# The fused front of a five-layer kernel: single-tile steps, a place of its own for each step of linear attention and router, four row slots, row deviation on ScalarE and VectorE

## The chip, the cores and the metric

The kernel runs on one core of a Trainium2 chip. The metric is device time in microseconds from one launch, the median of three runs. Beside it stands one profiled execution, whose trace gives every instruction's start and duration. Names used below: PE is TensorE (its weight loads are PEld), ACT is ScalarE, DVE is VectorE, POOL is GpSimd, SP is the sync engine that issues most DMAs.

## The reference

`x` is (16, 256, 128) float32, so 4096 rows of 128. Five residual layers follow each other:

```
x = x + 0.5 * net(layernorm(x))            # three matmuls with +-1 weights: 256->512->512->128, relu between
x = x + linear_attention(layernorm(x))     # q, k, v = relu(...), 32 heads of 4, out = (vk q) / (sum + 1e-15), projection, bias
x = x + 0.5 * net(layernorm(x))
x = x + 0.5 * experts(layernorm(x))        # 8 experts, top 2 by a router, softmax weights, gelu
x = x + attention_with_past(layernorm(x))  # 16 heads, two past states, gate
x = x + 0.5 * experts(layernorm(x))
layernorm: (x - mean) / sqrt(var + 1e-5) over the 128 columns
net:       h = relu(s0 * [x, -x] @ k0) * 2; h = relu(s1 * h @ k1) * 2; s2 * h @ k2
router:    top2 of x @ Wr + br
```

## The kernel before

`x` stays in SBUF as 32 tiles of 128 rows. Four tiles are a chunk (`CT`), so there are 8 chunks (`NCH`). The **front** is everything up to the router of the first expert layer. It makes 16 **passes** of the net over chunks: passes 0 to 7 (`A_AT`) are the first net, passes 8 to 15 (`B_AT`) the second one on the same chunks. Beside the A passes runs linear attention, beside the B passes the router with the scatter of rows to a DRAM list sorted by expert. When the last row is scattered, the expert blocks start: SP loads the rows of a block (`xb`) and its weights.

One pass on PE is: `turn_x` (four transposes), `first` (8 matmuls of 512 columns), four `mid` of 8 matmuls each, `last` (8 matmuls), `turn_y` (four transposes). ACT takes the relu of each 512-column bank (`relu`, L335) as the high part, DVE the remainder (`relu_lo`, L465) as the low part, and PE multiplies both. `turn_x` needs `xn`, the normalised chunk, whose high and low part ACT (`xh`) and DVE (`xl`) make. After `turn_y` DVE adds the result to `x` (L495).

The order is written out once, in `front_order`, as a list `FRONT` of events, and each engine walks the same list and does its part of every event. Engines run in order, so an event's place in the list is its place in each engine's queue. A pass has five slots, 0 to 4: after `mid` 0 (and `turn_y` of the pass before), after `mid` 1, after `mid` 2, after `mid` 3 and after `first` of the next pass. In the kernel before, the side work sits at fixed (step, slot) pairs after its pass:

- linear attention of a chunk: `l_turn`, `l_kv`, `l_q`, `l_sum` two passes later, `l_num` (two halves) and `l_proj` three passes later. All ACT events share one PSUM bank, all DVE events another: PE waits until the event before has been read out. `l_num` gives numerator and denominator in full width (256 columns each), and DVE takes the reciprocal of 128x256 values.
- router: `g_turn`, `g_lg` (logits), `g_rank`, then `scatter`, 8 indirect DMAs of 128 rows issued by POOL.

POOL does the layer norms. `stat` is 13 small operations (with a `pow`, L387) for the row deviation, `xn` and `l_xn` four tiles each (L399), and `g_rows` writes every row twice (L445, one copy for each chosen expert) into one of two slots of `xrow2`, with the row number behind it (L447). These three stand directly behind `turn_y` or `turn_x` in POOL's queue:

```
        yield "turn_y", n, 0
        layer = 1 if n in A_AT else 3
        yield "bn", CHUNK_OF[n], layer
        yield "stat", CHUNK_OF[n], layer
        yield ("l_xn" if layer == 1 else "g_rows"), CHUNK_OF[n], 0
```

## Time and profile before

| | us |
|---|---|
| median of 3 runs (1775.77 to 1780.70) | 1777.93 |
| the profiled execution's own time | 1776.04 |
| its span, first to last instruction | 1774.2 |
| POOL's last scatter in the front starts, its first | 391.27 |
| first matmul of the expert blocks | 405.93 |

| engine | busy, us | share of the span |
|---|---|---|
| PE | 1429.4 | 81% |
| DVE | 1026.7 | 58% |
| ACT | 831.9 | 47% |
| POOL | 692.0 | 39% |

The shares are means over stages with different limits, and the change touches only the first 406 us. So the front is read pass by pass: the start of DVE's addition at L495 marks the end of each pass.

### The profile page before, as it was taken

Reading aid. Unit: us, or ns where it says so; the run is one execution under the profiler, and the core shown is the slowest. Engines: PE = TensorE matmul, PEld = TensorE weight load, DVE = VectorE, ACT = ScalarE, POOL = GpSimd, SP = SyncE. Lnnn points to the kernel's source line nnn. Section 1 sums busy time; section 2 is a strip of 40 time slices with the busy share of each in tenths; the row PEclk is TensorE's granted clock in tenths of the full one; section 3 lists DMA queues with packets and bytes.
Section 4 is the critical chain, followed back from the end, with each engine's and each line's share of the span. In section 5 each row is a group of like instructions: output and inputs, shape, how many; then the busy total and the mean of one; then the engine's idle time right before and its main releaser. Section 6 shows DMA issues by size and latency. Waiting matters only on the chain.

```text
span 1774.2 us, 32744 instructions
## 1 busy us (share of the span) xinstructions
PE 1429.4 (81%) x9906; PEld 1083.5 (61%) x9906; DVE 1026.7 (58%) x2701; ACT 831.9 (47%) x1417; POOL 692.0 (39%) x1275
## 2 busy tenths in 40 slices
PE   5999977527995368999999999999999884329991
PEld 4777765427995145666666666666666553319991
DVE  3676664331223655778777777887777774422224
ACT  3433322103553234667666666666666652105550
POOL 5887678863553122222211122222121001745551
PEclk9999998758998568999999999999999996559996
DMA  6600000006774301111111100111110000136774
GB/s 197 280 1 1 1 13 25 27 29 188 226 230 144 107 30 51 39 46 44 44 44 44 35 24 30 44 44 44 44 44 16 16 1 10 52 103 212 226 224 147
DMA packets 94846, 138.85 MB, mean 78 GB/s; under 512 B 13955, under 2 KB 71819, under 8 KB 92706
## 3 DMA queue, kind: packets, MB, share of 16 engines
q1 hardware_dynamic: 84050, 120.32, 21.5%
q0 software_dynamic: 9088, 16.88, 2.7%
q8 instruction: 46, 0.75, 0.2%
q10 hardware_dynamic: 1616, 0.53, 0.1%
q14 instruction: 46, 0.38, 0.1%
HBM read 88.71 MB, written 50.79 MB: 79 GB/s over the span
## 4 chain that ended last, share of the span: by engine, by line
PE 47%; DVE 6%; ACT 4%; issue 3%; DMA 3%; POOL 3%; SPq 0%; ACTq 0%; POOLq 0%; DVEq 0%
PE banks L1158 11%; PE banks L1173 11%; PE banks L1133 11%; PE banks L663 4%; PE banks L673 4%; POOL sorted L595 3%; ACT work L1268 3%; PE banks L1180 2%; DVE x L861 2%; PE banks L1139 2%; DVE m_rec L1394 1%; PE banks L1198 1%; DMA shared<-mixed 1%; DVE m_own L1394 1%; ACT q_rec L1263 1%
## 5 line engine op out<-in xcount | busy, mean ns | idle before, releaser
L1268 ACT ACTIVATE work<-banks 128x1024 f32<-128x1024 f32 x384 | 377.7, 1024 | 99.6 <-PE banks L1158 98.7
L1394 DVE TENSOR_REDUCE m_rec<-banks 128x2 fp32r<-128x512 f32 x512 | 335.0, 684 | 74.3 <-PE banks L1133 73.2
L1363 POOL TENSOR_SCALAR parts<-shared,headmask 96x256 fp32r<-96x256 f32 x256 | 117.5, 475 | 463.5 <-PE banks L1139 346.0
L706 ACT ACTIVATE work<-banks,work 128x256 f32<-128x256 f32 x312 | 147.7, 473 | 203.2 <-PE banks L663 203.2
L1133 PE MATMUL banks<-wide,q_rec 96*128 96x512 f32 x512 | 227.9, 453 | 5.3 <-DVE m_rec L1394 4.6
L602 POOL DMA_INDIRECT mixed<-shared,row_index x156 | 153.3, 983 | 168.2 <-DVE shared L836 140.6
L1394 DVE TENSOR_REDUCE m_own<-banks 128x2 fp32r<-128x512 f32 x256 | 170.0, 686 | 49.2 <-PE banks L1133 48.7
L673 PEld LDWEIGHTS banks<-work 128*128 128x128 f32 x1248 | 187.6, 192 | 15.8
L663 PE MATMUL banks<-xn,work 128*128 128x256 f32 x624 | 189.2, 388 | 0.0
L673 PE MATMUL banks<-work 128*128 128x128 f32 x1248 | 188.7, 275 | 0.0
L1158 PE MATMUL banks<-q_rec,wide 128*128 128x256 f32 x1024 | 176.7, 295 | 10.4 <-ACT q_rec L1263 6.5
L1158 PEld LDWEIGHTS banks<-q_rec,wide 128*128 128x128 f32 x1024 | 152.4, 191 | 38.5 <-ACT q_rec L1263 17.3
L823 DVE COPY xn<-banks 128x256 f32<-128x256 f32 x78 | 33.1, 425 | 227.8 <-PE banks L654 227.8
L465 DVE SCALAR_TENSOR_TENSOR parts<-banks,parts 128x512 fp32r<-128x512 f32 x128 | 83.9, 687 | 121.4 <-ACT parts L335 120.3
L1173 PE MATMUL banks<-work,v_rec 128*32 128x256 f32 x2048 | 140.9, 387 | 6.5 <-ACT pvs L1249 6.5
L1133 PEld LDWEIGHTS banks<-wide,q_rec 96*128 96x128 f32 x512 | 95.8, 189 | 66.0 <-DVE m_rec L1394 51.0
L1133 PE MATMUL banks<-parts,q_own 96*128 96x512 f32 x256 | 109.2, 457 | 19.2 <-POOL q_own L1360 9.6
L335 ACT ACTIVATE parts<-banks 128x512 fp32r<-128x512 f32 x128 | 71.6, 603 | 99.9 <-PE banks L261 89.7
L260 PE MATMUL banks<-parts,k 128*128 128x512 f32 x256 | 111.5, 436 | 0.0
L261 PE MATMUL banks<-parts,k 128*128 128x512 f32 x256 | 106.2, 415 | 0.0
L663 PEld LDWEIGHTS banks<-xn,work 128*128 128x128 f32 x624 | 98.2, 197 | 1.5
L1158 PE MATMUL banks<-q_own,parts 128*128 128x256 f32 x512 | 92.5, 306 | 4.7 <-ACT work L1268 2.7
(252 smaller groups left out, 2403.4 us busy)
## 6 DMA issues: line engine op xcount, KB each, us to landing
work<-in_experts SPq DMA_DIRECT2D x78, 578.0 KB, 4.0
sorted<-shared SPq DMA_DIRECT2D x16, 1032.0 KB, 17.0
xb<-sorted SPq DMA_DIRECT2D x78, 129.0 KB
shared<-mixed SPq DMA_DIRECT2D x16, 512.0 KB, 3.9
shared<-draft_k SPq DMA_DIRECT2D x48, 128.0 KB, 2.6
shared<-draft_q SPq DMA_DIRECT2D x48, 128.0 KB, 2.6
shared<-draft_rq SPq DMA_DIRECT2D x48, 128.0 KB, 2.6
draft_k<-splits SPq DMA_DIRECT2D x16, 256.0 KB, 2.0
```

The lines of the kernel that those rows point to most:

```text
L260: pe.matmul(bank[:, e, :], w, b.h_hi[:, k, :], start=k == 0, stop=False)
L261: mm = pe.matmul(bank[:, e, :], w, b.h_lo[:, k, :], start=False, stop=k == HB - 1)
L602: nc.gpsimd.indirect_dma_start(b.mixed[:, :], bass.IndirectOffsetOnAxis(ap=b.row_index[:, n % DEPTH, h:h + 1], axis=0), b.yrow[:, n % DEPT ...
L663: pe.matmul(bank[:, m, 0:SLOTS], b.wb[:, n % DEPTH, P * m:P * m + P], b.bt[:, n % 2, :], start=True, stop=True).then_inc(s["z_full"], 1)
L673: mm = pe.matmul(bank[:, BLK_Y[n % 2], P * half:P * half + P], b.h[:, n % 2, k, P * half:P * half + P], b.wb[:, n % DEPTH, 512 + P * k:512 ...
L706: nc.scalar.activation(b.h[:, n % 2, m, :], bank[:, m, 0:SLOTS], ACT.Gelu, bias=b.wb[:, n % DEPTH, 1024 + m:1025 + m]).then_inc(s["z_gelu" ...
L1133: pe.matmul(out_s, lhs, rhs, start=True, stop=True).then_inc(s["s_full"], 1)
L1158: mm = pe.matmul(bank[:, st + n // 2, SEQ * (n % 2):SEQ * (n % 2) + SEQ], lhs, rhs, start=True, stop=True)
L1173: mm = pe.matmul(bank[32 * j:32 * j + 32, PV_BANK, 0:SEQ], val, b.p[:, first + j // 2, at:at + SEQ], start=t == 0, stop=t == BT - 1)
L1268: nc.scalar.activation(b.p[:, k.slot("unit", P_SLOTS), :].rearrange("p (a n) -> p a n", a=2), bank[:, st:st + 2, :], ACT.Exp, scale=SCALE) ...
L1363: ins = nc.gpsimd.tensor_scalar(b.k_own[0:QK, 4 * g + h, :], b.k_parts[:, g, 0:SEQ], b.headmask[0:QK, h:h + 1], 1.0, ALU.mult, ALU.mult)
L1394: nc.vector.reduce_max(cols[:, t, at:at + 2 * step:step], src.rearrange("p (a n) -> p a n", a=2), AX.X).then_inc(s["s_free"], 1)
```

## The change

1. Each step of linear attention and router has a slot number of its own, counted in slots from its pass (`LIN_AT`, `ROUTE_AT`; `LAST_ROUTES` for the last three passes). `l_sum` and `l_proj` no longer stand side by side, `l_proj` moves from step 3 to step 4, and the router's choice is split into `g_lg`, `g_pick`, `g_mark`.
2. `xn`, `l_xn` and `g_rows` are single-tile steps and move from POOL to ACT, as an activation with scale 1/deviation and bias -mean/deviation. The `k1` weights are made on ACT behind the first `xn`, no longer ahead of it.
3. DVE's `bn_aggr` (12 per A pass, 4 per B pass) gives mean and variance; `stat` on POOL falls from 13 to 8 operations. The rows' deviation (layer 3) leaves POOL: ACT takes a square root (`row_sd`), DVE five small operations (`row_rstd`).
4. Rows lie in four slots (`b.rows`), no longer two.
5. Linear attention: `kvm` holds 128+32 columns (one column per head for the denominator) where it had 256. The quotient is made row-wise (reciprocal of 64 values, no longer 256 per partition), and a new event `l_flip` transposes it back.

```diff
+LIN_AT = {"l_xn": (7, 10, 10, 10,), "bias": (11,), "l_turn": (12,), "l_kv": (13, 14,), "l_q": (15,), "l_sum": (16,), "l_num": (17, 18,), "l_flip": (21,), "l_proj": (24,)}
+ROUTE_AT = {"row_sd": (6,), "row_rstd": (7,), "g_rows": (8, 8, 9, 9,), "g_turn": (10,), "g_lg": (11,), "g_pick": (11,), "g_mark": (11,), "g_rank": (13,), "scatter": (13, 13,)}
...
+XN_AT = (-7, -5, -5, -4)
...
 def turn_y(n):
         yield "turn_y", n, 0
         layer = 1 if n in A_AT else 3
         yield "bn", CHUNK_OF[n], layer
-        yield "stat", CHUNK_OF[n], layer
-        yield ("l_xn" if layer == 1 else "g_rows"), CHUNK_OF[n], 0
+        if layer == 1:
+            yield "stat", CHUNK_OF[n], layer
...
 front_tensor:
-                    mm = pe.matmul(out[:, 256 * half:256 * half + 256], b.kv[:, t, 0:P], b.kv[:, t, P:3 * P],
+                    mm = pe.matmul(out[:, KVW * half:KVW * half + KVW], b.kv[:, t, 0:P], b.kv[:, t, P:P + KVW],
...
+        elif what == "l_flip":
+            pe.wait_ge(s["dve_free"], DVE_TURN["l_num", c, 1] + 1)
+            for t in range(CT):
+                mm = pe.transpose(out[:, P * t:P * t + P], b.ratio[:, t, :], b.ident[:, :])
+            mm.then_inc(s["act_full"], 1)
...
 front_scalar:
+    def normalised(out, t):
+        return nc.scalar.activation(out, b.x[:, t, :], ACT.Identity, bias=b.ln[:, 0, t:t + 1], scale=b.ln[:, 4, t:t + 1])
...
+        elif what == "row_sd":
+            tiles = slice(CT * c, CT * c + CT)
+            act.wait_ge(s["row_var"], c + 1)
+            nc.scalar.activation(b.ln[:, 2, tiles], b.ln[:, 1, tiles], ACT.Sqrt).then_inc(s["row_sd"], 1)
+        elif what == "g_rows":
+            if e == 0:
+                act.wait_ge(s["row_stat"], ROW_STATS * (c + 1))
...
+            ins = nc.scalar.activation(b.rows[c % RING][:, e, :, 0:C], b.x[:, t:t + 1, :].to_broadcast([P, 2, C]),
+                                       ACT.Identity, bias=b.ln[:, 0, t:t + 1], scale=b.ln[:, 4, t:t + 1])
...
 front_vector:
+            for t in range(CT * c, CT * c + CT):
+                nc.vector.bn_aggr(b.mv[:, t, :], b.bn[:, t, :]).then_inc(b.bn_done, 1)
...
+        elif what == "row_rstd":
...
+            v.wait_ge(s["row_sd"], c + 1)
+            nc.vector.reciprocal(r, sd).then_inc(done, 1)
+            v.wait_ge(done, n + 1)
+            nc.vector.scalar_tensor_tensor(t, whole, -0.5, r, ALU.mult, ALU.mult).then_inc(done, 1)
+            v.wait_ge(done, n + 2)
+            nc.vector.tensor_tensor(t, t, r, ALU.mult).then_inc(done, 1)
+            v.wait_ge(done, n + 3)
+            nc.vector.scalar_tensor_tensor(r, t, 1.5, r, ALU.add, ALU.mult).then_inc(done, 1)
+            v.wait_ge(done, n + 4)
+            nc.vector.scalar_tensor_tensor(shift, b.mv[:, tiles, 0], -1.0, r, ALU.mult, ALU.mult).then_inc(done, 1)
...
 Buffers:
-        b.xrow2 = shared[:, 0:2 * CT * 2 * ROW].rearrange("p (a j k f) -> p a j k f", a=2, j=CT, k=2)
+        b.rows = [place[:, at + n * CT * 2 * ROW:at + (n + 1) * CT * 2 * ROW].rearrange("p (j k f) -> p j k f", j=CT, k=2)
+                  for place, at in ((shared, 0), (work, 9 * CH)) for n in range(2)]
```

How the queues move is read best from the rows that each engine gets. First POOL in a B pass, before: L445 is `g_rows`, L447 the row numbers, L399 `xn`, L454 the scatter, L375 to L395 the 13 operations of `stat` for the next chunk's rows.

```order
L445 TENSOR_SCALAR shared<-x,ln 128x2x128 x4
L447 COPY shared<-own_rows 128x8
L399 TENSOR_SCALAR xn<-x,ln 128x128 x4
L454 DMA sorted<-shared,slot 32768x129 x8
L375 TENSOR_TENSOR ln<-bn 128x4
...
L387 TENSOR_TENSOR ln<-ln,half_power 128x4
```

The same place on POOL now (L490 is the row numbers, L499 the scatter; one B pass is the first two rows, the others are the passes behind it up to the end of the front):

```order
L490 COPY work<-own_rows 128x8
L499 DMA sorted<-work,slot 32768x129 x8
L490 COPY shared<-own_rows 128x8
L499 DMA sorted<-shared,slot 32768x129 x8
...
L499 DMA sorted<-work,slot 32768x129 x16
```

Only the row numbers and the scatter are left to POOL there, and nothing waits behind a scatter but the next one. ACT in one B pass, before (L335 relu, L362 the router's transposed rows, L344 `xh`, L352 the net's output):

```order
L335 ACTIVATE parts<-banks 128x512
L362 COPY work<-banks 128x512
L335 ACTIVATE parts<-banks 128x512 x2
L344 CAST xh<-banks 128x512
L335 ACTIVATE parts<-banks 128x512 x5
L352 ACTIVATE y<-banks,sc 128x512
```

ACT in one B pass now (L359 relu, L396 `row_sd`, L362 `xn`, L412 `xh`, L406 `g_rows`, L420 the net's output, L432 the router's rows):

```order
L396 ACTIVATE ln<-ln 128x4
L362 ACTIVATE xn<-x,ln 128x128
L359 ACTIVATE parts<-banks 128x512
L412 CAST xh<-banks 128x512
L359 ACTIVATE parts<-banks 128x512
L406 ACTIVATE work<-x,ln 128x2x128 x2
L362 ACTIVATE xn<-x,ln 128x128
L359 ACTIVATE parts<-banks 128x512 x4
L406 ACTIVATE work<-x,ln 128x2x128 x2
L420 ACTIVATE y<-banks,sc 128x512
L359 ACTIVATE parts<-banks 128x512
L432 COPY work<-banks 128x512
```

Nine steps have come in between the relus, one of them a square root whose input DVE makes. PE at the end of an A pass, before (L251/L252 `first`, L307 `l_proj`, L297 `l_sum`, L268 `last`):

```order
L251 MATMUL banks<-xh,k 128x512
L252 MATMUL banks<-xl,k 128x512
L307 MATMUL banks<-wp,work 128x128 x4
L297 MATMUL banks<-work 128x256 x4
L268 MATMUL banks<-parts,k 128x512
```

PE now (L331 `l_proj`, L302 `l_kv`, L284 `last`, L290 `turn_y`, L305 `l_q`, L276 `mid`, L326 `l_flip`, L313 `l_sum`):

```order
L331 MATMUL banks<-wp,work 128x128 x4
L302 MATMUL banks<-wkv,xT 128x256 x2
L284 MATMUL banks<-parts,k 128x512
...
L290 MATMUL banks<-ident,y 128x128 x4
L305 MATMUL banks<-xT,wq 128x512
L276 MATMUL banks<-parts,k 128x512
...
L326 MATMUL banks<-ident,work 128x128 x4
L313 MATMUL banks<-work 128x160 x4
```

`l_sum` has become narrower and is two stages of the net away from `l_proj`.

## Rows read from the trace of the kernel before

**Rows 1.** Busy time by stage: an A pass, a B pass, the tail after the last addition
```profile
core 0: us, PE busy (x) PEld busy (x) DVE busy (x) ACT busy (x) POOL busy (x), PEclk, DMA share, GB/s
115.93:137.01 21.08, 19.53 (x95) 15.92 (x95) 15.06 (x30) 7.89 (x14) 17.69 (x49) 1.00 0.00 1
...
260.20:282.70 22.50, 16.02 (x72) 12.96 (x72) 10.39 (x39) 6.32 (x11) 19.30 (x31) 0.85 0.08 25
...
366.50:401.30 34.80, 4.36 (x18) 3.85 (x18) 10.79 (x56) 2.10 (x3) 21.07 (x32) 0.52 0.08 25
```

**Rows 2.** Timeline, DVE: the addition L495 after passes 0, 1, 3, 9, 14, 15
```profile
41.12 0.68 DVE L495 TENSOR_TENSOR x<-x,banks 128x512 f32<-128x512 f32 x1
53.31 0.68 DVE L495 TENSOR_TENSOR x<-x,banks 128x512 f32<-128x512 f32 x1
...
95.41 0.68 DVE L495 TENSOR_TENSOR x<-x,banks 128x512 f32<-128x512 f32 x1
...
222.01 0.68 DVE L495 TENSOR_TENSOR x<-x,banks 128x512 f32<-128x512 f32 x1
...
328.03 0.68 DVE L495 TENSOR_TENSOR x<-x,banks 128x512 f32<-128x512 f32 x1
...
366.50 0.69 DVE L495 TENSOR_TENSOR x<-x,banks 128x512 f32<-128x512 f32 x1 [3.71 <-PE banks L274]
```

**Rows 3.** Timeline, POOL, one B pass: start, duration, instruction
```profile
277.96 0.22 POOL L375 TENSOR_TENSOR ln<-bn 128x4 f32<-128x4 f32 x1
...
282.21 4.85 POOL L445 TENSOR_SCALAR shared<-x,ln 128x256 f32<-128x256 f32 x4
...
290.48 1.12 POOL L454 DMA_INDIRECT sorted<-shared,slot  x1 [0.18 <-issue]
...
300.46 0.22 POOL L375 TENSOR_TENSOR ln<-bn 128x4 f32<-128x4 f32 x1
```

**Rows 4.** Timeline, PE, between two turn_y of B passes and later; idle time in brackets
```profile
243.86 0.60 PE L274 MATMUL banks<-ident,y 128*128 128x128 f32 x4
...
253.33 0.50 PE L251 MATMUL banks<-xh,k 128*128 128x512 f32 x1 [1.64 <-DVE xl L485]
...
259.40 0.60 PE L274 MATMUL banks<-ident,y 128*128 128x128 f32 x4
...
287.35 1.09 PE L312 MATMUL banks<-ident,shared 128*128 128x128 f32 x4 [4.84 <-POOL shared L447]
```

**Rows 5.** Timeline, PE, an A pass: l_sum behind l_proj
```profile
151.82 1.99 PE L297 MATMUL banks<-work 128*128 128x256 f32 x8 [1.55 <-DVE x L510]
```

**Rows 6.** Groups by line, ACT: count, busy us, mean ns
```profile
L335 ACT ACTIVATE parts<-banks 128x512 fp32r<-128x512 f32 x128 | 71.6, 603 | 99.9 <-PE banks L261 89.7 <-PE banks L252 9.9
...
L352 ACT ACTIVATE y<-banks,sc 128x512 f32<-128x512 f32 x16 | 11.0, 690 | 63.3 <-PE banks L269 63.3
...
L1249 ACT COPY pvs<-banks 128x256 f32<-128x256 f32 x8 | 3.0, 371 | 2.7 <-PE banks L1173 2.7
```

**Rows 7.** Groups by line, ACT: loading a function table
```profile
L706 ACT ACT_TABLE_LOAD x2 | 2.6, 1283 | 0.0
```

**Rows 8.** Groups by line, DVE in the front
```profile
L504 DVE RECIPROCAL work<-work 128x256 f32<-128x256 f32 x16 | 28.1, 1754 | 0.5
...
L523 DVE MAX8 top<-lg 128x8 f32<-128x8 f32 x32 | 3.0, 156 | 0.3
```

**Rows 9.** Timeline: the last chunk's router, its first scatter, the first expert block
```profile
382.27 1.09 PE L312 MATMUL banks<-ident,shared 128*128 128x128 f32 x4 [15.80 <-POOL shared L447]
...
391.27 1.12 POOL L454 DMA_INDIRECT sorted<-shared,slot  x1 [9.15 <-DVE slot L558]
...
405.93 0.69 PE L654 MATMUL banks<-ident,xb 128*128 128x128 f32 x2 [15.51 <-DMA xb<-sorted]
```

**Rows 10.** Timeline: the k1 weights on ACT, the first matmul of pass 0
```profile
11.23 2.09 ACT L1658 ACTIVATE k<-shared,sc 128x2048 fp32r<-128x2048 uint8 x1
...
22.14 0.79 PE L251 MATMUL banks<-xh,k 128*128 128x512 f32 x1 [1.40 <-DVE xl L485]
```

More of the change, by code:

```diff
@@ L34 @@
 NE = 8
+LH = 32
+KVW = C + LH
 NH = 16
@@ L153, in front_order @@
+XN_AT = (-7, -5, -5, -4)
+XN_STAT_AT = -10
+SPAN = 5
 def front_order():
     beside = {}
-    for c, a in enumerate(A_AT):
-        for step, slot, what, e in ((2, 0, "l_turn", 0), (2, 1, "l_kv", 0), (2, 2, "l_kv", 1), (2, 3, "l_q", 0),
-                                    (2, 4, "l_sum", 0), (3, 0, "l_num", 0), (3, 2, "l_num", 1), (3, 4, "l_proj", 0)):
-            beside.setdefault((a + step, slot), []).append((what, c, e))
-    for c, at in enumerate(B_AT):
-        late = {14: ((1, 2), (1, 3), (1, 4)), 15: ((1, 5), (1, 5), (1, 5)), 13: ((2, 0), (2, 1), (2, 2))}
-        for (step, slot), what in zip(late.get(at, ((2, 0), (2, 2), (2, 4))), ("g_turn", "g_lg", "g_rank")):
-            beside.setdefault((at + step, slot), []).append((what, c, 0))
@@ L165, in side, with put @@
-    def side(n, slot):
-        for what, c, e in beside.get((n, slot), []):
-            yield what, c, e
-            if what == "l_proj":
-                yield "bn", c, 2
-                yield "stat", c, 2
-            if what == "g_rank":
-                yield "scatter", c, 0
-    def ready(n):
-        if n < PASSES:
-            if n in A_AT:
-                yield "bn", CHUNK_OF[n], 0
-                yield "stat", CHUNK_OF[n], 0
-            yield "xn", n, 0
+    def put(at, slot, *event):
+        beside.setdefault(SPAN * at + slot, []).append(event)
@@ new lines, in front_order @@
+    for c, at in enumerate(A_AT):
+        for what, slots in LIN_AT.items():
+            for e, slot in enumerate(slots):
+                put(at, slot, what, c, e)
+        put(at, slot, "bn", c, 2)
+        put(at, slot, "stat", c, 2)
+    for c, at in enumerate(B_AT):
+        for what, slots in LAST_ROUTES.get(at, ROUTE_AT).items():
+            for e, slot in enumerate(slots):
+                put(at, slot, what, c, e)
+    for n in range(2, PASSES):
+        if n in A_AT:
+            put(n, XN_STAT_AT, "bn", CHUNK_OF[n], 0)
+            put(n, XN_STAT_AT, "stat", CHUNK_OF[n], 0)
+        for j, slot in enumerate(XN_AT):
+            put(n, slot, "xn", n, j)
@@ L181, in turn_y @@
+    def side(n, slot):
+        yield from beside.get(SPAN * n + slot, [])
     def turn_y(n):
@@ L184, in turn_y @@
         yield "bn", CHUNK_OF[n], layer
-        yield "stat", CHUNK_OF[n], layer
-        yield ("l_xn" if layer == 1 else "g_rows"), CHUNK_OF[n], 0
-    yield from ready(0)
+        if layer == 1:
+            yield "stat", CHUNK_OF[n], layer
+    for n in range(2):
+        yield "bn", CHUNK_OF[n], 0
+        yield "stat", CHUNK_OF[n], 0
+    for j in range(CT):
+        yield "xn", 0, j
     yield "turn_x", 0, 0
-    yield from ready(1)
+    for j in range(CT):
+        yield "xn", 1, j
     yield "first", 0, 0
@@ L212, in front_order @@
     yield from turn_y(PASSES - 1)
-    yield from side(PASSES, 5)
+    for when in sorted(beside):
+        if when >= SPAN * PASSES:
+            yield from beside[when]
 FRONT = list(front_order())
@@ L360, in front_scalar @@
             nc.scalar.activation(b.qT[:, :], src, ACT.Relu).then_inc(s["act_free"], 1)
+        elif what == "l_flip":
+            nc.scalar.copy(b.ratioT[:, :], src).then_inc(s["act_free"], 1)
         elif what == "g_turn":
@@ L404, in front_gpsimd @@
             stat(c, e)
-        elif what == "xn":
-            if c > 0:
-                pool.wait_ge(s["xt_full"], c)
-            for j in range(CT):
-                ins = normalised(b.xn[:, j, :], CT * CHUNK_OF[c] + j)
-            ins.then_inc(s["xn_ready"], 1)
+        elif what == "xn" and e == CT - 1:
             if c == 0:
@@ L424, in front_gpsimd @@
                 nc.gpsimd.memset(b.m_rec[:, :, :].bitcast(F32), 0.0).then_inc(b.fills, 1)
[L425 to L430 removed]
+        elif what == "bias":
             if c == 0:
@@ L435, in front_gpsimd @@
             nc.gpsimd.tensor_tensor(xs, xs, b.pb0[:, None, :].to_broadcast([P, CT, C]), ALU.add).then_inc(s["biased"], 1)
-        elif what == "g_rows":
+        elif what == "g_rows" and e == 0:
             if c == 0:
@@ L512, in front_vector @@
             choose(v, nc, b, m, c, src, s["dve_free"], DVE_TURN[what, c, e] + 1)
+        elif what == "g_pick":
+            pick(v, nc, b, m, c)
+        elif what == "g_mark":
+            mark(v, nc, b, m, c)
         elif what == "g_rank":
@@ L810, in moe_vector @@
             choose(v, nc, b, s, c, bank[:, MOE_LG, :], *s.at("lg_ready", c + 1))
+            pick(v, nc, b, s, c)
+            mark(v, nc, b, s, c)
             if c > 0:
```

176 lines of the change are left out of this document (104 added, 72 removed).

## The prediction
> **What bounds the kernel now.** I went from the table by stage to the ends of the passes, then to the queues. The chain that ended last is followed back only into the attention, so for the front it says nothing.
>
> In an A pass PE is busy 19.53 of 21.08 us at clock 1.00, in a B pass 16.02 of 22.50 at 0.85, and in the tail 4.36 of 34.80 [rows 1]. So the passes beside linear attention are bound by PE, those beside the router are not. The ends of the passes [rows 2] give the stretches that I sum over: 12.2 us for pass 1, which has no side work; 42.1 from the end of pass 1 to that of pass 3; 126.6 for the six passes 4 to 9; 106.0 for passes 10 to 14; 38.5 for pass 15. The tail, to the end of the last scatter, is 391.3 + 10.0 - 366.5 = 34.8 [rows 3, 9].
>
> POOL's queue shows why a B pass takes 22.5 us [rows 3]: 4.25 for `stat` (277.96 to 282.21), 8.3 for rows (4.85), row numbers and `xn` (3.1) to 290.48, 10.0 for eight scatters (to 300.46), and the next `stat` starts at once. PE waits for it: 4.84 us for the rows before `g_turn`, and 1.64 for `xl` at `first` [rows 4]. Where POOL is not yet late, two `turn_y` are 259.40 - 243.86 = 15.5 us apart with that one wait of 1.64 in between [rows 4]. So PE needs 13.9 us for a B pass. In an A pass the wait is one: `l_sum` behind `l_proj`, 1.55 us for the bank that DVE reads out [rows 5].
>
> **A passes.** `l_sum` and `l_num` go from 256 to 160 columns. One took at most 1.99 us [rows 5], so both save up to 2 x 1.99 x 3/8 = 1.5, and `l_flip` adds four transposes, 0.6 like `turn_y`'s [rows 4]. PE work: 19.53 - 0.9 = 18.6. The 1.55 goes, because two stages of the net now lie between the two steps. What is late next: `l_num`'s second half waits for DVE to have read the first. DVE has the relu remainder, `xl` and the first half ahead of it, and one `mid` to do it in. I put 0.4 there (bounds 0 and the 1.55 that goes). A pass: 19.0 against 21.1. DVE gets lighter where it matters: two reciprocals of 1.75 us [rows 8] become two of a quarter of the width (0.44 if time goes with width). Its busy time of about 15 us [rows 1] loses 2.6 and gains 12 `bn_aggr`. That operation is not in the trace. The nearest row, an operation on 8 values, is 156 ns [rows 8]; I take 0.1 to 0.28 each, so 1.2 to 3.4 us. DVE stays at 14 to 16 of 19.
>
> ACT gets eight single-tile steps. A 256-wide copy is 371 ns, a 512-wide relu 603, and a scale read per partition costs 690 - 603 = 87 [rows 6]. So 128 columns with scale and bias read are 255 + 2 x 87 = 430 ns, and eight are 3.4 us. On top of 7.89 busy and 0.6 for the flip's copy that makes about 12 of 19 us. They lie beside PE's matmuls; were ACT full, they would cost their 3.4 us.
>
> **B passes.** POOL keeps 10.0 for the scatter and 0.2 for row numbers, so it no longer bounds. PE's floor is 13.9. ACT: 6.32 [rows 1], 1.7 for `xn`, four rows of 256 columns at 371 + 174 = 545 ns, so 2.2, and a square root 0.2: 10.4. DVE: 10.39 [rows 1], plus 0.4 to 1.1 for `bn_aggr` and 1.2 for one addition and `row_rstd`'s five, at about the 0.16 of a small operation [rows 8] and a little for each chained start: 12 to 12.7. Nothing is full, but DVE is near, and the queues now hang on each other: `row_sd` needs DVE's variance, `row_rstd` needs ACT's root, `g_rows` needs `row_rstd`, and behind `g_rows` in ACT's queue stand the relus of `first`, then the net's output y. I followed one pass from `turn_y` at 0. Logits are read at 3.7, and choose, pick and mark (21 small operations, 2.9 us at the 0.14 to 0.16 of such) keep DVE to 7.1. The relu remainder and `xl` end at 8.3, just when PE wants `first`. `row_rstd` ends at 9.5, two tiles of rows and one of `xn` at 11.0, the four relus at 13.1, two more tiles at 14.1, y at 14.9. PE would have wanted y at 14.2. So the pass is 15.1 us. Bounds: 13.9, and 17.5 if both waits of a B pass seen now (1.64 and half of 4.84) came back as one of 3.6.
>
> The table loads: today's front needs one set. The new order has one more load, 1.28 us [rows 7], ahead of the first `row_sd`, and one for the softmax weights behind the last rows. The first lies in ACT's slack of pass 9, the second beside 20 us of scatter. Without that cover they cost 2.6.
>
> **Start.** `xn` of chunk 0 takes 1.7 on ACT where POOL took 3.1, and `stat` has five chained operations fewer, which is worth 1 us net of `bn_aggr`. But the 2.09 us of `k1` [rows 10] now stand ahead of `xh`, of which the transposes hide half. `first` starts 1.3 us earlier (bounds 0 and 2.6).
>
> **Passes 2 and 3.** Before, POOL is late there too, and all side work starts two slots earlier. Now 6.4 us of linear attention per chunk (18.6 - 12.2) begin at pass 2 with a third, and pass 3 has three quarters: 24.4 + 2.1 + 4.8 = 31.3 against 42.1.
>
> **Passes 10 to 14.** What was put off is paid here. Pass 10: 12.2 + 4.3 left of linear attention + 1.7 router + 0.4 = 18.6. Pass 11: 16.0. Three more at 15.1. Together 79.9 against 106.0.
>
> **Pass 15 and tail.** Before, 38.5 us: POOL's queue holds two scatters, `stat` and rows ahead of PE. Now 24 of the net's 48 matmuls (5.8, half of a pass of 12.2 less its transposes), side work 1.7, `last` 2.0, y and transposes 2.1: 11.6. The tail is POOL's again, since three scatters come late. The one for chunk 5 starts 2.8 before the last addition and ends at 7.3. The one for chunk 6 waits for its rank until 8.4 and ends at 18.4. The last chunk's slots are known at 15.5 (rows at 6; then the 9.0 us that lie between `g_turn` and the first scatter in [rows 9], plus chunk 6's share of DVE), so it follows directly and ends at 28.5. Then 4.7 us to the first expert matmul as now (401.3 to 405.93). Behind that no instruction is changed.
>
> **Sum**, savings: start 1.3; to pass 3 10.8; passes 4 to 9 6 x 2.1 = 12.6; passes 10 to 14 26.1; pass 15 26.9; tail 34.8 - 28.5 = 6.3. Together 84.0 us. Against the profiled execution's 1776.0 that is 1692. The median of the runs is 1.9 above that execution, so I predict 1694. A difference under 0.3%, 5 us, could not be told from none here.
>
> **Rivals.**
> *Waits nearly vanish* (B pass 14.0, A pass 18.7): 5 x 1.1 + 8 x 0.3 + some in the tail, 1685. For: ACT is under three quarters full. Against: the walk above shows y late.
> *ACT and DVE pace the B pass.* If `bn_aggr` or the semaphore hops are dearer and the pass is 17.5, that is 5 x 2.4 = 12; A passes at 20.3 add 8 x 1.3 = 10; a tail back at 34.8 adds 6. Together 1722. For: four hops between two engines in each pass. Against: neither is full.
> *The clock falls.* A B pass runs at 0.85 today [rows 1]. If waits of 1.2 us are enough to bring that back, PE needs 16.0 in place of 13.9, 2.1 x 5, and about 1705. Against: A passes wait 1.55 us in one piece at clock 1.00 [rows 1, 5]. The Trainium skill's "TensorE: Matmul & The Clock Gate", Part 1, says that the throttled state is the default and activity releases it, which would allow this rival; the row of the A pass decides for full clock.
> *Hidden anyway.* If the expert blocks could not start earlier because something else holds them at 405.9, nothing is won: 1778. But SP waits there only for the row lists and the scatters, DMA is 8% busy in the tail [rows 1], and the first block's matmul waits for its rows' DMA [rows 9].
> *Slower.* ACT in order: `row_sd` stands ahead of the relus and waits for DVE, whose own queue waits for ACT's relus and PE's logits. This loop costs 84 us, and the kernel gets slower, from 84 / 8 = 10.5 us of wait per B pass, a pass of 25.6. Place: `row_sd` in slot 1. With 30% more it would give 1800. It would need each hop ten times what small operations show.
> The Trainium skill's "ScalarE: Activation LUTs", section on table sets, advises to batch calls by set and lists sqrt apart from exp, with relu and copy in every set. A set change at each root would be the case against this edit: 8 x 2 loads of 1.28 [rows 7] is 20 us of ACT. The instruction list of the changed kernel has only the two loads named above, so I give it no chance of its own.
>
> **Chances.** Forecast 0.55; waits vanish 0.15; ACT and DVE pace 0.17; clock 0.07; hidden 0.02; slower 0.04. The range takes in the first four but for their edges: 1684 to 1728; the likeliest's own is 1686 to 1706. Faster 0.94, same 0.02, slower 0.04.
>
> **What would show it.** Ends of passes 9 and 14 near 197 and 277; additions about 19 and 15 us apart; granted clock near 1.00 up to pass 15; PE's waits for y or `xl` in B passes about 1 us; POOL idle between scatters until pass 15, then 24 in a row; last scatter ending near 317 and the first expert matmul near 322; the rest as long as before, 1368 us. Wrong: passes that stay above 17.5, or a tail over 34.

## The result and the profile after

The changed kernel takes 1695.48 us (median of 4 runs, 1693.65 to 1696.75) against 1776.85 us (1774.53 to 1780.70) for the kernel before on the same chip: a ratio of 0.9539, 95% interval 0.9519 to 0.9559. The profiled execution took 1695.25 us, its span is 1693.4. The forecast was 1694.

Busy time by stage after: pass 1, an A pass, pass 10, a B pass, and the tail from the last addition to the end of the last scatter. It answers to [rows 1].

```profile
core 0: us, PE busy (x) PEld busy (x) DVE busy (x) ACT busy (x) POOL busy (x), PEclk, DMA share, GB/s
39.53:53.41 13.88, 13.00 (x58) 9.32 (x57) 8.62 (x28) 7.41 (x16) 7.91 (x22) 1.00 1.01 416
84.81:103.48 18.67, 18.67 (x100) 15.52 (x99) 13.21 (x44) 11.32 (x23) 8.28 (x23) 1.00 0.01 1
197.07:221.35 24.28, 20.59 (x108) 17.17 (x108) 16.59 (x66) 11.67 (x23) 7.34 (x13) 0.93 0.05 15
250.68:264.93 14.25, 14.25 (x74) 11.32 (x73) 11.54 (x50) 9.77 (x21) 7.92 (x10) 1.00 0.12 39
289.70:318.75 29.05, 6.87 (x34) 6.09 (x34) 15.41 (x91) 6.47 (x11) 22.20 (x24) 0.58 0.17 53
```

In an A pass and in a B pass PE is busy from end to end at clock 1.00, so both now last exactly as long as PE's work. Pass 10, where the last linear attention and the first router meet, is the exception: 3.7 us of waits and a clock of 0.93. The ends of the passes answer to [rows 2]; these are the additions after passes 0, 1, 3, 9, 10, 14 and 15:

```profile
39.53 0.68 DVE L562 TENSOR_TENSOR x<-x,banks 128x512 f32<-128x512 f32 x1
53.41 0.68 DVE L562 TENSOR_TENSOR x<-x,banks 128x512 f32<-128x512 f32 x1
...
84.81 0.68 DVE L562 TENSOR_TENSOR x<-x,banks 128x512 f32<-128x512 f32 x1
...
197.07 0.68 DVE L562 TENSOR_TENSOR x<-x,banks 128x512 f32<-128x512 f32 x1
...
221.35 0.68 DVE L562 TENSOR_TENSOR x<-x,banks 128x512 f32<-128x512 f32 x1
...
278.91 0.68 DVE L562 TENSOR_TENSOR x<-x,banks 128x512 f32<-128x512 f32 x1
...
289.70 0.69 DVE L562 TENSOR_TENSOR x<-x,banks 128x512 f32<-128x512 f32 x1 [1.78 <-PE banks L290]
```

The first matmul of pass 0 ([rows 10] before):

```profile
20.61 0.79 PE L267 MATMUL banks<-xh,k 128*128 128x512 f32 x1 [2.00 <-DVE xl L552]
```

From these, the saving by stage in us beside the forecast:

| stage | before | after | saved | forecast |
|---|---|---|---|---|
| start, to the first matmul | 22.14 | 20.61 | 1.5 | 1.3 |
| passes 1 to 3 | 54.3 | 45.3 | 9.0 | 10.8 |
| passes 4 to 9 | 126.6 | 112.3 | 14.3 | 12.6 |
| passes 10 to 14 | 106.0 | 81.8 | 24.2 | 26.1 |
| pass 15 | 38.5 | 10.8 | 27.7 | 26.9 |
| tail, to the end of the last scatter | 34.8 | 29.05 | 5.7 | 6.3 |

The two rows that close the front, the last scatter and the first matmul of an expert block ([rows 9] before):

```profile
317.80 0.95 POOL L499 DMA_INDIRECT sorted<-work,slot  x1 [0.30 <-issue]
```

```profile
323.47 0.69 PE L738 MATMUL banks<-ident,xb 128*128 128x128 f32 x2 [18.05 <-DMA xb<-sorted]
```

The front is 405.93 - 323.47 = 82.5 us shorter. What follows took 1369.9 us against 1368.3, with no instruction changed in it. In the experiments below that part, unchanged in all of them, took between 1361 and 1370 us. So what a change is worth in the front is read there, by the start of the first expert matmul, and not from the median; the two can differ by some us.

ACT in a B pass (before: the listing of rows ahead of the prediction), from the first rows to the net's output y:

```profile
258.39 1.09 ACT L406 ACTIVATE shared<-x,ln 128x256 f32<-128x256 f32 x2 [0.58 <-DVE ln L549]
259.39 0.48 ACT L362 ACTIVATE xn<-x,ln 128x128 f32<-128x128 f32 x1
259.78 2.02 ACT L359 ACTIVATE parts<-banks 128x512 fp32r<-128x512 f32 x4
261.68 1.09 ACT L406 ACTIVATE shared<-x,ln 128x256 f32<-128x256 f32 x2
262.67 0.69 ACT L420 ACTIVATE y<-banks,sc 128x512 f32<-128x512 f32 x1
```

With `turn_y` at 249.24 as 0, the rows start at 9.15, the four relus end at 12.6, and y ends at 14.12. The next `turn_y` starts at 14.25. The chain DVE, ACT, DVE, ACT of the row deviation costs ACT one wait of 0.58 us and PE none. What the new operations cost, grouped by line over the front:

```profile
L362 ACT ACTIVATE xn<-x,ln 128x128 f32<-128x128 f32 x64 | 29.2, 486 | 14.4 <-POOL ln L458 14.4
L530 DVE BATCH_NORM_AGGREGATE mv<-bn 128x2 f32<-128x6 f32 x128 | 12.1, 157 | 1.1
L571 DVE RECIPROCAL work<-work 128x64 f32<-128x64 f32 x16 | 8.9, 554 | 0.5
L406 ACT ACTIVATE shared<-x,ln 128x256 f32<-128x256 f32 x16 | 8.7, 601 | 2.0 <-DVE ln L549 2.0
```

### The profile page after: what moved, and what is told of

Its sections match the earlier page's. It is cut to its first block, busy times and chain, and to the rows that moved or that the text cites. A ratio compares the mean times of both kernels' runs of the same rounds, so it can differ in the third digit from the quotient of the medians.

```text
span 1693.4 us, 32793 instructions
## 1 busy us (share of the span) xinstructions
PE 1408.9 (83%) x9938; PEld 1068.6 (63%) x9938; DVE 1020.2 (60%) x2877; ACT 889.8 (53%) x1563; POOL 529.8 (31%) x923
## 4 chain that ended last, share of the span: by engine, by line
PE 50%; DVE 6%; ACT 5%; issue 4%; POOL 4%; DMA 3%; SPq 0%; ACTq 0%; POOLq 0%; DVEq 0%
PE banks L1259 12%; PE banks L1244 11%; PE banks L1219 11%; PE banks L747 4%; PE banks L757 4%; POOL sorted L679 3%; ACT work L1354 3%; PE banks L1266 2%; PE banks L1225 2%; DVE x L947 2%; PE banks L1284 1%; DVE m_rec L1480 1%; DMA shared<-mixed 1%; DVE m_own L1480 1%; ACT q_rec L1349 1%
## 5 line engine op out<-in xcount | busy, mean ns | idle before, releaser
L276 PE MATMUL banks<-parts,k 128*128 128x512 f32 x256 | 107.4, 420 | 0.6 <-DVE parts L510 0.6
L359 ACT ACTIVATE parts<-banks 128x512 fp32r<-128x512 f32 x128 | 71.3, 594 | 63.6 <-PE banks L277 59.8
L277 PE MATMUL banks<-parts,k 128*128 128x512 f32 x256 | 100.4, 392 | 0.0
```

What stands on the lines that cost most here:

```text
L276: pe.matmul(bank[:, e, :], w, b.h_hi[:, k, :], start=k == 0, stop=False)
L277: mm = pe.matmul(bank[:, e, :], w, b.h_lo[:, k, :], start=False, stop=k == HB - 1)
```

## The experiments

All are made from the changed kernel. A pass is the distance of two additions. "A pass" is a steady one (of passes 6 to 8), "B pass" the median of passes 12 to 14 (of 13 and 14 in rows_pool and sd_pool, where pass 12 is longer), "last" is the start of the last addition. Times are medians, ratios are to the kernel before on the same chip; that kernel took 1774 to 1777 us on the chips used.

| kernel | us | ratio, 95% interval | A pass | pass 10 | B pass | last |
|---|---|---|---|---|---|---|
| changed kernel | 1695.48 | 0.9539, 0.9519 to 0.9559 | 18.67 | 24.3 | 14.25 | 289.7 |
| old_places | 1803.21 | 1.0158, 1.0138 to 1.0178 | 23.9 | 26.8 | 17.5 | 405.4 |
| rows_pool | 1765.42 | 0.9940, 0.9923 to 0.9957 | 18.66 | 25.4 | 24.0 | 343.1 |
| wide_lin | 1726.71 | 0.9726, 0.9708 to 0.9744 | 22.5 | 28.8 | 14.3 | 321.9 |
| wide_lin2 | 1713.69 | 0.9659, 0.9629 to 0.9688 | 20.7 | 28.5 | 14.3 | 309.9 |
| sd_pool | 1699.41 | 0.9569, 0.9552 to 0.9585 | 18.66 | 22.3 | 14.6 | 293.4 |
| late_xn | 1777.72 | 1.0017, 1.0001 to 1.0032 | 23.9 | 28.8 | 21.0 | 378.9 |
| proj_apart | 1748.64 | 0.9854, 0.9828 to 0.9881 | 20.9 | 25.8 | 21.0 | 350.8 |
| fills_late | 1690.13 | 0.9522, 0.9507 to 0.9537 | 18.66 | 24.3 | 14.3 | 289.4 |
| pass10 | 1689.58 | 0.9524, 0.9509 to 0.9540 | 18.65 | 21.5 | 14.3 | 289.9 |
| tail | 1691.83 | 0.9542, 0.9528 to 0.9556 | 18.65 | 24.3 | 14.3 | 290.7 |
| two_slots | 1693.28 | 0.9550, 0.9534 to 0.9566 | 18.66 | 24.4 | 14.3 | 289.8 |
| spread | 1693.69 | 0.9532, 0.9505 to 0.9558 | 18.67 | 22.1 | 14.2 | 288.9 |

**The old places.**

```diff
-LIN_AT = {"l_xn": (7, 10, 10, 10,), "bias": (11,), "l_turn": (12,), "l_kv": (13, 14,), "l_q": (15,), "l_sum": (16,), "l_num": (17, 18,), "l_flip": (21,), "l_proj": (24,)}
+LIN_AT = {"l_xn": (5, 5, 5, 5,), "bias": (5,), "l_turn": (10,), "l_kv": (11, 12,), "l_q": (13,), "l_sum": (14,), "l_num": (15, 17,), "l_flip": (18,), "l_proj": (19,)}
...
+ROUTE_AT = {"row_sd": (5,), "row_rstd": (5,), "g_rows": (5, 5, 5, 5,), "g_turn": (10,), "g_lg": (12,), "g_pick": (12,), "g_mark": (12,), "g_rank": (14,), "scatter": (14, 14,)}
...
+XN_AT = (-8, -8, -8, -8)
+XN_STAT_AT = -8
```

> The changed kernel's split of work between the engines, but linear attention, router and the normalisations stand where the kernel before has them. Theory A (the relief of GpSimd is most of the gain, the places a smaller part): the rows now stand on ScalarE right behind the transposed output and wait there some 5 us for VectorE's deviation, with the relus behind them, so a pass beside the router takes 17 to 18.5 us in place of 14.3; a pass beside linear attention gets its 1.5 us wait for the bank back, 19.7 to 20.3 in place of 18.7. Together 1715 to 1728 us. Rival B (the places are nothing but order, GpSimd was all): within 5 us of the changed kernel, 1691 to 1700. Rival C (the places are the change): back above 1750.

Measured: 1803 us, 1.6% slower than the kernel before. Rival C held, further out than I had meant it. The B pass came as expected (17.5), the A passes did not: 24.5 and 23.7 for passes 1 and 2, 30.8 to 31.0 for passes 3 to 5, 23.5 to 23.9 for 6 to 9, in these with PE busy 19.44 and its clock at 1.00. The waits of PE, then of ACT, in a pass of 23.9 (who waited <- for what: us in total, times, longest):

```profile
PE banks L302 <- ACT work L425: 2.1, 1, 2.1
PE banks L313 <- DVE x L582: 1.5, 1, 1.5
...
```

```profile
ACT work L362 <- POOL ln L458: 4.4, 1, 4.4
```

The first expert matmul starts at 434.73 us. So in the front the places are worth 111 us with this split of work (108 of the whole time), and the split at the old places is a loss of 29 (26). Two things could be behind the long A pass: ACT held up by POOL's deviation, or the bank that DVE reads out.

**ACT's wait taken away, then the bank's.** First the tiles of linear attention and of the net stand later; in the second kernel the projection moves too, away from the next chunk's sum.

```diff
 late_xn, against old_places:
-"l_xn": (5, 5, 5, 5,), "bias": (5,)
+"l_xn": (8, 8, 9, 9,), "bias": (9,)
-XN_AT = (-8, -8, -8, -8)
-XN_STAT_AT = -8
+XN_AT = (-7, -5, -5, -4)
+XN_STAT_AT = -10
 proj_apart, against late_xn:
-"l_proj": (19,)
+"l_proj": (21,)
```

> The kernel with the old places, with one difference: ScalarE's normalised tiles of linear attention stand three to four places later, and those of the net and their deviation where the changed kernel has them. In the kernel with the old places ScalarE waited 4.4 us per pass for GpSimd's deviation ahead of these tiles, with relus and copies behind them. Theory A (this waiting in ScalarE's queue is what made the old places slow): passes beside linear attention fall from 23.9 (30.8 for three of them) to 19.5 to 20.5 us, with the 1.5 us wait for the bank left; passes beside the router stay at 17.5, since their rows still wait there; 1715 to 1735 us. Rival (the single-tile steps or linear attention's places in TensorE's order cost the time): passes of 22 us or more, over 1755.

> The run before with late normalised tiles, with linear attention's projection two places later, between the next chunk's two quotient halves, so that it no longer stands right ahead of the next chunk's sum. Theory B (what made the old places slow is the one bank that VectorE reads out: the sum waits 2.7 us for the projection to be added, the addition waits behind the four remainders of the next net, and TensorE runs at half clock behind the wait): passes beside linear attention fall from 23.9 to 19.4 to 20.4 us; passes beside the router stay at 21, since there TensorE waits 4.0 us for the normalised tiles behind the rows in ScalarE's queue; 1745 to 1755 us. Rival (the relus that stand behind single tiles on ScalarE cost the time, and the wait only shows it): 22 us or more per pass, over 1763.

The first theory fell for passes 6 to 8, and the total, 1778 us, lies in the rival's range. ACT's wait of 4.4 us is gone, and with it PE's 2.1 us, and the pass still takes 23.9: PE now waits 1.1 us longer at the other place, and with its clock at 0.93 its work takes 20.5 us in place of 19.4. (For passes 1 to 5 the theory held: 24.5, 23.7 and three of 30.8 became 13.9, 16.1 and three of 23.9.) The waits of PE in such a pass of late_xn:

```profile
PE banks L313 <- DVE x L582: 2.7, 1, 2.7
...
```

L582 is the projection's addition, L313 the next chunk's sum. DVE's addition stands behind the four remainders of `first`, these behind ACT's relus. With the projection apart the 2.7 us are gone and the pass is 20.9, with PE's clock back at 1.00, against 19.4 to 20.4 expected; the total, 1749 us, is in the expected range. 1.2 us of the pass is a new wait of the projection for DVE's quotient, which now stands right ahead of it:

```profile
PE banks L331 <- DVE work L575: 1.2, 1, 1.2
...
```

The B passes of both kernels show what places do to each other. With `xn` late but the rows still at slot 5, PE waits 4.1 us for `xn` behind the rows in ACT's queue, and a pass is 21.0, longer than the 17.5 of the kernel in which both stood at their old places (the row is from proj_apart):

```profile
PE banks L259 <- ACT xn L362: 4.1, 1, 4.1
```

**The rows back on POOL.**

```diff
 front_gpsimd, g_rows; the ACT form is taken out:
+            ins = nc.gpsimd.tensor_scalar(b.rows[c % RING][:, e, :, 0:C], b.x[:, t:t + 1, :].to_broadcast([P, 2, C]),
+                                          b.ln[:, 4, t:t + 1], b.ln[:, 0, t:t + 1], ALU.mult, ALU.add)
```

> Only the rows go back to GpSimd, as one multiplication and addition per tile; places and everything else stay. Theory A: GpSimd's scatter (10 us) stands ahead of the next chunk's rows (4.9 us) and these ahead of the router's transposes, and from those to the next scatter lie 9 us, so the loop closes at 23 to 24 us per pass beside the router in place of 14.3; with pass 15 that gives 1745 to 1760 us. Rival: GpSimd has only 15.1 us of work per pass, so a pass takes 15 to 15.5 and the total is 1698 to 1706.

Measured 24.0 us per B pass and 1765 us, some 5 above the range, since passes 10 to 12 took 25.3 to 26.4. The loop is as the theory said; its shares are not. POOL's queue (start, duration, instruction):

```profile
278.67 0.96 POOL L494 DMA_INDIRECT sorted<-work,slot  x1 [0.30 <-issue]
279.68 2.17 POOL L481 TENSOR_SCALAR work<-x,ln 128x256 f32<-128x256 f32 x4
...
293.72 1.03 POOL L494 DMA_INDIRECT sorted<-work,slot  x1 [11.73 <-DVE slot L637]
```

10.0 for the scatter, 2.2 for the rows (I had 4.9), and 11.7 from the rows to the next scatter, in which POOL is idle. That is not a full engine; it is a loop through four engines' queues, closed because the scatter stands ahead of the next rows in one queue. Keeping the rows out of it is worth 75 us of the front (the first expert matmul starts at 398.37) and 70 of the whole time.

**Linear attention in the wide form, twice.** (The second differs by one place.)

```diff
 wide_lin; wide_lin2 has "l_proj": (20,)
-b.kvm, b.den, b.ratio for 128 + 32 columns; l_flip
+b.kvm, b.den, b.ratio for 256 columns, as in the kernel before
-"l_num": (17, 18,), "l_flip": (21,), "l_proj": (24,)
+"l_num": (17, 18,), "l_proj": (21,)
```

> Linear attention as before the change: 256 columns for sum and quotient, reciprocals 256 wide, no transposes back, its projection three places earlier, because the quotient's buffer is wanted again by then; everything else is the changed kernel. Theory A (TensorE's own work bounds a pass beside linear attention): 19.5 to 19.7 us in place of 18.7, and pass 10 a little longer, so 1702 to 1707 us. Rival (VectorE has become the bound there, 13.2 + 2.6 us and its waits): 20.5 to 21, so 1710 to 1716. Rival (linear attention's form is hidden): within 2 us of the changed kernel.

> Linear attention in the wide form again, with its projection one place earlier than in the first run of it, where it stood right ahead of the next chunk's sum and made that wait 1.7 us for the bank. Theory (that wait was the place's doing; the form itself costs TensorE's 1.2 us and VectorE's longer reciprocals): passes of 20.2 to 21.2 us in place of 22.5, and 1708 to 1716 us. Rival (VectorE's 15.2 us and its waits set the pace whatever the place): 22 us or more.

The first run gave 22.5 us per A pass, over all three expectations, and 31 us in all, 33 of them in the front. Its waits name the cause, and it was one of my making: slot 21 is also the slot of the next chunk's sum.

```profile
PE banks L313 <- DVE x L568: 1.7, 1, 1.7
PE banks L320 <- DVE work L564: 1.0, 1, 1.0
```

One place earlier the 1.7 us go and the pass is 20.7, as expected. This pair is the cleanest measure of what one place is worth: the same instructions, one place apart, 1.8 us per A pass and 12.8 us of the front (first expert matmul at 356.18 and 343.39). What is left, 20.7 against 18.67, is the form's own price: 1.0 of PE's work (19.70 busy) and 1.0 of waiting for DVE's 1.75 us reciprocal. With pass 10 it makes 20 us of the front.

**The row deviation back on POOL.**

```diff
 turn_y, and row_sd, row_rstd taken out:
-        if layer == 1:
-            yield "stat", CHUNK_OF[n], layer
+        yield "stat", CHUNK_OF[n], layer
```

> The rows' deviation goes back to GpSimd's eight operations, with no square root on ScalarE and no chain of five on VectorE; the rows stay on ScalarE. Theory A: in the passes beside the router the eight operations stand behind a scatter that ends some 6 us after the transposed output, and end at about 9.1 us, when ScalarE comes to the rows anyway; a pass stays at 14.3 to 14.8. In the tail they stand behind the scatter of chunk 5 and the last scatter ends 3.5 us later. Total 1698 to 1702 us. Rival (the deviation on ScalarE and VectorE is what took GpSimd off the path): a pass of 17 us or more, 1710 or more. Rival (fewer waits on ScalarE and VectorE): faster, 1690 to 1693.

The total lies in the expected range: 1699.4, 3.9 us more. The front does not agree so well: the last scatter starts 6.3 us later (324.15), where 3.5 was expected, and the part behind the front was 2.4 us shorter in this run. Passes 11 and 12 take 17.0 and 17.5 us: behind a scatter POOL makes two deviations of eight operations each, linear attention's and the rows', and ACT waits 2.6 and 3.4 us for the second; then the passes take 14.6. Pass 10 is 2 us shorter, 22.3 us. PE waits there before L347 (L348 in the changed kernel) for 1.36 us in place of 1.84, and its clock stays at 1.00. Moving the deviation to ACT and DVE is worth 6 us of the front.

**Two row slots.**

```diff
-                if c >= RING:
-                    act.wait_ge(m[f"rows_{c % RING}"], 128 * (c // RING))
-                    act.wait_ge(s["act_full"], ACT_TURN["g_turn", c - RING, 0] + 1)
+                if c >= 2:
+                    act.wait_ge(m[f"rows_{(c - 2) % RING}"], 128 * ((c - 2) // RING + 1))
+                    act.wait_ge(s["act_full"], ACT_TURN["g_turn", c - 2, 0] + 1)
```

> The rows lie in two slots in place of four: the rows of a chunk wait for the scatter of the chunk two before it. Theory (in the passes a scatter ends 1.9 us or more before the slot is wanted; only the last chunks' rows come closer together than scatters): nothing up to pass 15; the last chunk's rows wait for chunk 5's scatter, start at about 300.6 us in place of 294.2, and the last scatter ends 3.4 us later: 1698 to 1700. Rival (the four slots carry the passes): passes of 15 us or more, over 1703. Rival (no need at all): within 0.5 us.

No pass moves; the last scatter starts at 319.8 in place of 317.8, so the tail pays 2.0 us and not 3.4, and expert blocks start at 325.4. The total, 1693.3, is no guide (the ratio of 0.9550 against 0.9539 is inside both intervals). So the four slots are worth 2 us, all of it in the tail.

**Pass 1.** Two attempts, the second inside the run called spread.

```diff
 fills_late:
-            elif c == 2:
+            elif c == 4:
                 nc.gpsimd.memset(b.v_own[:, :, :, D:D + 1], 1.0).then_inc(b.fills, 1)
 spread:
-        for j, slot in enumerate(XN_AT):
+        for j, slot in enumerate((-6, -5, -5, -4) if n == 3 else XN_AT):
```

> GpSimd's six fills for later stages move from behind chunk 2's normalisation to behind chunk 4's, when its queue has room. Theory (pass 1 took 13.9 us in place of 12.2 because these fills stood ahead of chunk 3's deviation, on which ScalarE waited with four relus behind it): pass 1 takes 12.3 to 12.8 us and the whole is 1.1 to 1.6 us faster, 1693.9 to 1694.4. Rival (pass 1 is long because ScalarE has the tiles themselves ahead of the relus, not because of the wait): 13.5 or more and under 0.4 us in all.

It fell: pass 1 is 53.11 - 39.22 = 13.89, as before. The six fills stand behind both deviations in POOL's queue already in the changed kernel, so moving them frees nothing that ACT waits for. The median is lower, but not by this: the front ends at 323.1 and the rest, 1366 us, made the difference. POOL is busy there with two deviations, one behind the other, 3.1 us each and both needed by ACT. ACT in pass 1 of the changed kernel:

```profile
47.86 0.50 ACT L362 ACTIVATE xn<-x,ln 128x128 f32<-128x128 f32 x1 [2.16 <-POOL ln L458]
48.26 2.04 ACT L359 ACTIVATE parts<-banks 128x512 fp32r<-128x512 f32 x4
```

The same in spread, where that one tile stands behind the relus:

```profile
44.96 2.72 ACT L359 ACTIVATE parts<-banks 128x512 fp32r<-128x512 f32 x5
47.70 0.49 ACT L362 ACTIVATE xn<-x,ln 128x128 f32<-128x128 f32 x1
```

> Two places far from each other, each read from its own passes. First: chunk 3's first normalised tile moves behind the relus of the next net's first layer. Theory (ScalarE waited 2.2 us there for GpSimd, which makes two deviations in a row, 3.1 us each, and held four relus back): pass 1 takes 12.3 to 12.8 us in place of 13.9. Rival (the pass is that long by its pipeline): 13.5 or more. Second: the first routed chunk's logits stand one net product after linear attention's last quotient and not beside it, choice and marks in the next pass, its rank two places later. Theory (one bank serves all that VectorE reads out; TensorE's waits for it, 3.7 us in pass 10, vanish once one product lies between any two such steps): passes 10 and 11 together 36.5 to 37.5 us in place of 39.3. Rival (what leaves pass 10 comes back in pass 11, as in the run before): 39 or more.

The first half came out: pass 1 is 51.99 - 39.38 = 12.6 us. So it was the wait and not the tiles themselves, though the number that the rival gave for fills_late had held.

**Pass 10.** Once alone, and as the second half of spread. The entry is for the first routed chunk:

```diff
 pass10:
+8: {"row_sd": (6,), "row_rstd": (7,), "g_rows": (8, 8, 9, 9,), "g_turn": (12,), "g_lg": (13,), "g_pick": (14,), "g_mark": (14,), "g_rank": (16,), "scatter": (16, 16,)}
 spread:
+8: {"row_sd": (6,), "row_rstd": (7,), "g_rows": (8, 8, 9, 9,), "g_turn": (12,), "g_lg": (14,), "g_pick": (15,), "g_mark": (15,), "g_rank": (17,), "scatter": (17, 17,)}
```

> Only the first routed chunk's steps stand later: transposes, logits, choice, marks and rank move by 2 to 3 places, out of the stretch in which VectorE also has linear attention's sum and both quotient halves of the last chunk. Theory (pass 10 took 24.3 us in place of 18.6 because both kinds of side work stand one behind the other in VectorE's queue): passes 10 and 11 together take 35 to 36.5 us in place of 39.3, 3 to 4 us less in all, 1691.5 to 1692.5. Rival (pass 10 is long by TensorE's own work, 20.6 us busy): the two passes stay within 1 us of 39.3.

The waits of PE in pass 10 of the changed kernel, all for one of the two banks that side work shares:

```profile
PE banks L348 <- DVE work L575: 1.8, 1, 1.8
PE banks L336 <- ACT work L428: 0.7, 1, 0.7
PE banks L343 <- DVE work L564: 0.6, 1, 0.6
PE banks L321 <- DVE work L575: 0.6, 1, 0.6
```

In pass10 they become these, over passes 10 and 11:

```profile
PE banks L343 <- DVE work L575: 1.9, 1, 1.9
PE banks L343 <- DVE rank L634: 0.7, 1, 0.7
```

And in spread these:

```profile
PE banks L343 <- DVE x L582: 2.2, 1, 2.2
PE banks L348 <- DVE rank L634: 1.4, 1, 1.4
```

Passes 10 and 11 together take 39.4 and 39.9 us against 39.3. Both of my theories fell, and the rival's number held each time. In pass10 the waits did fall, from 3.7 to 2.6 us over the two passes, but the granted clock fell too, from 0.96 to 0.91, and PE was busy 36.9 us in place of 35.6; so the lower clock took back what the shorter waits had given, and TensorE's own work, which that rival named, is not shown as the cause. The wait found another partner: the logits beside the second quotient half, then beside the projection, which I had overlooked in slot 54. Nine bank events of DVE fall into these two passes and there is one bank for them. I did not find a place that is free on both sides, and leave open whether there is one.

**The tail.**

```diff
-13: ... "g_mark": (12,), "g_rank": (14,), "scatter": (14, 15,)
+13: ... "g_mark": (11,), "g_rank": (12,), "scatter": (12, 12,)
-14: {"row_sd": (8,), "row_rstd": (8,), "g_rows": (8, 9, 10, 10,), "g_turn": (11,), "g_lg": (11,), "g_pick": (12,), "g_mark": (13,), "g_rank": (14,), "scatter": (14, 15,)}
+14: {"row_sd": (6,), "row_rstd": (7,), "g_rows": (8, 8, 9, 9,), "g_turn": (10,), "g_lg": (10,), "g_pick": (10,), "g_mark": (10,), "g_rank": (12,), "scatter": (12, 12,)}
```

> In the last pass and the tail alone: chunk 5's marks, rank and scatter stand one or two places earlier, chunk 6's rows and choice too. Theory (the tail is three scatters in a row from the moment that chunk 5's slots are known, which was 4 us after GpSimd had come free): chunk 5's scatter starts 1.5 to 3 us earlier and the last one ends 1.5 to 2.5 us earlier, 1693 to 1694. Rival (the last chunk's slots then come too late, since its deviation stands behind chunk 6's choice on VectorE): the gap comes back ahead of the last scatter, within 0.5 us of 1695.5.

Chunk 5's scatter starts 2.0 us earlier, chunk 6's does not: its slots are no sooner known. `turn_y` of the last pass now waits 1.1 us for y, and the last addition is 1.0 later. The gap returns ahead of chunk 6's scatter, one chunk before the place that the rival named:

```profile
286.15 0.98 POOL L499 DMA_INDIRECT sorted<-shared,slot  x1 [2.20 <-DVE slot L642]
...
298.44 0.98 POOL L499 DMA_INDIRECT sorted<-work,slot  x1 [2.26 <-DVE slot L642]
```

The last scatter starts at 318.1. None of the four kernels made to be faster can be told from the changed kernel in its time, and of their parts only the tile of pass 1 is a gain that its own pass shows; by the end of the front passes 10 and 11 and the tail had used it up (first expert matmul at 323.47 in spread too).

**Not tried.** `xn` and `l_xn` alone back on POOL, and the `k1` weights ahead of the first `xn`, have no run of their own, so what these two parts of the change are worth is not shown.

## Why the prediction was right, and where it was off

**The bound.** That POOL's queue set the B pass was right, and rows_pool shows it: with the rows alone back in that queue the pass is 24 us. But I said nothing of how much the places carry. My walk took them as given. old_places shows that without them the split of work would have been slower than the kernel before.

**A passes.** 18.67 against 19.0. PE's work was right (18.6). The term that was mis-sized is the wait of `l_num`'s second half: 0.4 forecast, none in the trace. ACT has 11.3 us (about 12 forecast), DVE 13.2 (14 to 16). `bn_aggr` is 157 ns alone, but four in a row take 0.38 us, so 95 ns each, just under my lower bound. A single tile on ACT is 486 ns where I had 430, the double row 601 where I had 545. The Trainium skill's "ScalarE: Activation LUTs", section "What ACT_TABLE_LOAD costs", gives 186 ns, 0.833 per column and 93 per operand read by partition, an estimate of 479 and 585 ns here; the trace agrees within 16 ns. Four tiles in a row take 1.65 us, so each adds 0.39 behind the first, and the sum on ACT came out below mine all the same.

**B passes.** 14.3, 14.25 and 13.98 us for passes 12 to 14 against 15.1. The walk had the order right and each step a little too dear, in us after `turn_y`: `xl` ends at 8.3 (8.3 forecast), the row deviation at 9.1 (9.5), the relus at 12.6 (13.1), the rows at 13.5 (14.1), y at 14.1 (14.9). Of the 0.8 us half is the deviation's chain, whose five operations start 0.2 us apart, and the rest the four relus (1.9 in place of 2.1) and y (0.6 in place of 0.8), as steps in a row overlap on ACT. The rows themselves took what I gave them. PE's floor is 14.0 to 14.3, and I had 13.9. So y was not late, and the rival in which the waits vanish (B pass 14.0, A pass 18.7) was the better description of the steady passes. The bound of 17.5 holds a slip: 1.64 and half of 4.84 are 4.1 and not 3.6, so it should have been 18.0; no B pass of the changed kernel came near it.

**Pass 10** is the largest miss: 24.3 us against 18.6. I counted 4.3 us of linear attention, 1.7 of the router and one wait of 0.4. There are 3.7 us of waits for the shared banks, and the matmuls behind the longest of them run at the lower of the clock's two levels, 0.43 us apart in place of 0.23:

```profile
211.42 0.41 PE L348 MATMUL banks<-taken,lower 128*128 128x32 f32 x2 [1.84 <-DVE work L575]
...
...
213.45 0.63 PE L267 MATMUL banks<-xh,k 128*128 128x512 f32 x1
```

By the first and last start of `first` (211.88 to 214.73, seven steps) that is 2.85 us in place of 1.6, at a granted clock of 0.56 in this stretch and 0.93 in the pass. sd_pool, where that wait is 1.36 us and the clock stays at 1.00, has 22.3 us for the pass. The five passes came to 81.8 against 79.9 only because the others were shorter than forecast.

**Passes 1 to 3.** 1.8 us less were saved than forecast, 1.7 of them in pass 1: 13.9 in place of 12.2. I took its length from the kernel before, where ACT had no tiles. ACT's queue now holds a tile that waits for POOL ahead of four relus; spread took that away and got 12.6.

**Pass 15 and tail.** 10.8 and 29.05 against 11.6 and 28.5. Chunk 5's scatter starts 1.5 us before the last addition (2.8 forecast) and ends 8.3 behind it (7.3). Chunk 6's scatter starts 9.0 after the last addition (8.4 forecast), its slots 0.45 us late for POOL; chunk 7's slots are known at 16.3 (15.5) and wait for POOL. Three scatters in a row carry the tail, as forecast.

**The table loads** lie where they were expected, one ahead of the first `row_sd`, in pass 9:

```profile
181.69 1.28 ACT L396 ACT_TABLE_LOAD   x1
182.98 0.21 ACT L396 ACTIVATE ln<-ln 128x4 f32<-128x4 f32 x1
```

Pass 9 took 18.9 us against 18.67 (and 18.66 in sd_pool, which has no root), so nearly all of it was covered. The other new one, for the softmax weights, starts at 298.99, beside the scatters of the tail. The prediction took from the Trainium skill's "ScalarE: Activation LUTs", section on table sets, that relu and copy are in every set. The trace agrees: relus and copies stand between the eight roots, and seven of the eight had no load.

**The clock.** In the B passes it went from 0.85 to 1.00, with no wait of PE left; a clock that falls behind a wait, as in that rival, came in pass 10 alone.

**The sum** was 84.0 against 82.5 in the front, from six terms each within 2 us. The errors partly cancelled: the steady passes were shorter, pass 1 and pass 10 longer than forecast. Pass 10 alone was 5.7 us off, so that the total came so close (1695.5 against 1694) is in part luck.

## What to carry to other kernels

When engines walk one list in order, price a move of work between engines together with its place. Here the same split of work gave 1803 us at the old places and 1695 at the new, and a single step moved by one place was worth 13 us of the front. Two steps that share a bank which another engine has to read out need a piece of independent work between them, and all the steps that a moved one could meet in its new slot have to be listed before it is moved: three of my own placements ran into a neighbour that I had not looked up. Read such a change stretch by stretch, since the part behind it varied by more (9 us) than any of the small edits was worth.
